# Attention as one stream of steps, with two pairs of score banks and one bank each for transposed weights and z

**Profiler page.** The page is one execution under the profiler, slowest core; times in us unless marked ns, Lnnn a source line. Parts: engine busy times, 40 slices in busy tenths (PEclk is TensorE's granted clock), DMA queues, the critical chain, the costliest instruction groups (busy, mean ns, idle before and its releaser), DMA issues.

```text
span 1334.7 us, 25788 instructions
## 1 busy us (share of the span) xinstructions
PE 1155.4 (87%) x8581; PEld 1049.6 (79%) x8581; DVE 741.4 (56%) x2073; ACT 472.9 (35%) x1019; POOL 440.5 (33%) x475
## 2 busy tenths in 40 slices
PE   1767999999999999999999999997952899999991
PEld 1656888988888888898798798795841799999990
DVE  4287344565565565665665665566541455555554
ACT  0433434344344244344344344342301333333330
POOL 5450212233533532632632632532622112212220
PEclk9877889699599599699699689787655999999995
DMA  8501000000000000000000000000007711111128
GB/s 180 97 24 43 10 1 9 1 4 15 19 2 18 19 2 18 18 0 18 18 0 18 18 0 10 18 2 9 19 12 195 194 35 41 39 41 39 41 80 239
DMA packets 62948, 52.26 MB, mean 39 GB/s; under 512 B 29071, under 2 KB 57220, under 8 KB 62869
## 3 DMA queue, kind: packets, MB, share of 16 engines
q1 hardware_dynamic: 42003, 35.90, 10.8%
q0 software_dynamic: 11024, 12.83, 3.7%
q10 hardware_dynamic: 9842, 2.57, 1.0%
HBM read 32.69 MB, written 18.48 MB: 38 GB/s over the span
## 4 chain that ended last, share of the span: by engine, by line
PE 78%; DVE 7%; DMA 6%; issue 4%; ACT 2%; ACTq 1%; POOL 1%; DVEq 1%; SPq 0%; POOLq 0%
PE bank L1371 13%; PE bank L1499 12%; PE s_pair L1551 9%; PE bank L1485 8%; PE bank L1563 6%; PE bank L1519 6%; PE s_pair L1417 5%; PE s_pair L1413 4%; PE bank L1462 3%; DMA y_d<-y_row,xt 2%; PE bank L1522 2%; PE bank L1468 2%; PE bank L1364 1%; PE bank L1509 1%; DVE score L1167 1%
## 5 line engine op out<-in xcount | busy, mean ns | idle before, releaser
L749 POOL TENSOR_TENSOR score<-score,smax 96x384 f32<-96x384 f32 x192 | 158.5, 827 | 278.8 <-DVE smax L1170 277.1
L1499 PE MATMUL bank<-v,eT 96*96 96x65 f32 (+1 forms) x1536 | 197.1, 275 | 0.0
L1499 PEld LDWEIGHTS bank<-v,eT 96*96 96x96 f32 x1536 | 193.2, 209 | 0.3
L917 ACT COPY eT<-bank 96x384 f32<-96x384 f32 x192 | 91.3, 475 | 228.8 <-PE bank L1485 228.7
L1551 PE MATMUL s_pair<-xT,w_now 96*128 96x128 f32 (+1 forms) x1296 | 156.5, 277 | 3.3 <-DVE w_now L484 1.8
L1551 PEld LDWEIGHTS s_pair<-xT,w_now 96*128 96x128 f32 (+1 forms) x1296 | 154.6, 194 | 3.9 <-DVE xT L1261 3.9
L803 POOL DMA_INDIRECT y_d<-y_row,xt x54 | 51.9, 961 | 242.5 <-DVE y_row L1284 242.5
L1485 PE MATMUL bank<-ident,score 96*96 96x96 f32 x768 | 127.5, 301 | 3.7 <-ACT score L921 3.7
L1563 PE MATMUL bank<-w_now,hidT 128*128 128x192 f32 x648 | 115.3, 328 | 0.0
L1170 DVE TENSOR_REDUCE smax<-score 96x4 f32<-96x384 f32 x192 | 105.5, 549 | 6.6
L921 ACT ACTIVATE score<-score 96x384 f32<-96x384 f32 x192 | 100.3, 522 | 19.7 <-POOL score L749 19.3
(11 more groups left out here) (238 smaller groups left out, 2065.6 us busy)
## 6 DMA issues: line engine op xcount, KB each, us to landing
experts_w<-in_L_ffn_w SPq DMA_DIRECT2D x16, 576.0 KB
xt<-xs_d SPq DMA_DIRECT2D x54, 97.0 KB, 1.9
r_d<-h_keep SPq DMA_DIRECT2D x8, 279.0 KB
txt_d<-txt_h SPq DMA_DIRECT2D x22, 84.0 KB, 1.7
h_in<-txt_d SPq DMA_DIRECT2D x8, 231.0 KB
last_r<-r_d SPq DMA_DIRECT2D x3, 576.0 KB, 6.7
last_ya<-y_d SPq DMA_DIRECT2D x3, 576.0 KB, 8.7
last_yb<-y_d SPq DMA_DIRECT2D x3, 576.0 KB, 7.3
```

Of the source, the lines that this page charges most:

```text
L749: pool.tensor_tensor(score[:, at], score[:, at], smax[:, at].unsqueeze(2).broadcast_to([SL, UH, SL]), ALU.subtract).then_inc(s["shifted"], 1)
L917: act.copy(eT[:, k % 2, :], t_bank[k % 2][0:SL, 0:UH * SL]).then_inc(s["et_out"], 1)
L1499: ins = pe.matmul(z_bank[k % 2][0:SL, h * w:(h + 1) * w], eT[:, k % 2, at * SL:(at + 1) * SL], v[:, g, u * UH + h, :], start=True, stop=True)
```

**Old kernel.**

| | us |
|---|---|
| time, median of 3 | 1347.15 (1340.83 to 1353.72) |
| profiled execution | 1336.44 |
| its span in the trace | 1334.7 |
| TensorE busy (matmul) | 1155.4, 87% |
| VectorE busy | 741.4, 56% |
| ScalarE busy | 472.9, 35% |
| GpSimd busy | 440.5, 33% |
| chain of waits: TensorE | 78% |

**Reference program.**

```python
# layer a: 12 heads of 64, causal
q, k, v = h @ W_Q + b_Q, h @ W_K + b_K, h @ W_V + b_V
z = softmax(where(causal, q @ k.T / sqrt(64), -inf)) @ v
h = z @ W_O + b_O                      # with layer norms and residuals around it
# layer b: 12 heads of 16, no mask
n = layernorm(h)
q, k, v = n @ qkv_w
x = h + (softmax(q @ k.T * 16 ** -0.5) @ v) @ proj_w + proj_b
# router and experts
h2 = layernorm(x)
logits = h2 @ gate_w + gate_b          # 8 experts, the two best of each token
out = x + sum(w_e * (gelu(h2 @ w1[e] + b1[e]) @ w2[e] + b2[e]))
```

**Change tried.** The bodies and their loop go. One stream of steps, fully unrolled, takes their place: each step begins one unit (layer a of sequence q and layer b of sequence q-3 in turn), and the work of the old front is spread over the steps, a table (`AFTER`) giving the step of each sequence's fills. The projections of group n+1 are done one in each step of group n. Layer norms 1 and 3 are done for each sequence; layer norms 1 and 2, which follow each other, are computed from the same statistics. There are two pairs of score banks, one bank each for transposes and z, and two banks for fills. Buffers for h, q, k, v and the rows that are scattered are double.

```diff
-RING = 4
-LAG_T, LAG_PV, LAG_PROJ = 3, 4, 6
+LAG_T, LAG_PV = 3, 4
+LAG_B = 3
+PER = 2 * UN
+ROUND = G * PER
+AFTER = {"zT": 9, "wo": 11, "yT": 13, "qk2": 14, "v2": 16, "z2T": 28, "pj": 30, "h2T": 33}
+NORM1, NORM3 = AFTER["wo"] + 1, AFTER["pj"] + 1
+GATE = PER * (G - 1) + AFTER["h2T"] + 1
+EX, RANK, SCATTER = GATE + 2, GATE + 4, GATE + 6
+RES, STATS0, NORM0 = 2, 14, 19
+STEPS = PER * (B - G) + SCATTER + TOPK * G
+def unit_at(t):
+    i, place = divmod(t, PER)
+    u, second = divmod(place, 2)
+    q = i - LAG_B * second
+    return ("ab"[second], q, u) if t >= 0 and 0 <= q < B else None
+def fills_of(t):
+    if t < 0:
+        return projections(0)
+    n, place = divmod(t, ROUND)
+    wide = []
+    if n + 1 < NG:
+        if place < 2:
+            wide = [("nT", n + 1, place)]
+        elif place < 2 + len(projections(0)):
+            wide = [projections(n + 1)[place - 2]]
+    own = []
+    for what, after in AFTER.items():
+        q = seq_at(t, after)
+        if q is not None:
+            own += [(what, q, 0), (what, q, 1)] if what == "zT" else [(what, q)]
...
+    return own[:1] + wide + own[1:]
@@
-        s_pair = psum("s_pair", [128, 2, 512])
-        banks = first_banks + [s_pair[:, k] for k in range(2)] + [psum(f"bank{k}", [128, 512]) for k in range(4, 8)]
+        s_pair0 = psum("s_pair0", [128, 2, 512])
+        middle_banks = [psum(f"bank{k}", [128, 512]) for k in range(4, 6)]
+        s_pair1 = psum("s_pair1", [128, 2, 512])
+        s_pairs = [s_pair0, s_pair1]
@@
-        t_bank, z_bank = banks[4:6], banks[6:8]
-        g_bank = banks[0:2] + z_bank
+        t_bank, z_bank = banks[4], banks[5]
+        g_bank = banks[0:2]
@@
-        def attn_bodies(eng, body):
-            for n in range(FIRST_FULL + 1):
-                body(Body(n, n))
-            with eng.Fori(FIRST_FULL + 1, LAST_FULL + 1) as i:
-                body(Body(FIRST_FULL, i))
-            for n in range(LAST_FULL + 1, NG + 2):
-                body(Body(n, n))
+        def attn_steps(step):
+            for at in range(-1, STEPS):
+                step(at)
@@ TensorE
-                at_least(pe, s["score_out"], b.units_before + k)
+                at_least(pe, s["score_out"], k - 1)
-                        to = s_pair[0:SL, r, j * SL:(j + 1) * SL]
+                        to = s_pairs[k % 2][0:SL, r, j * SL:(j + 1) * SL]
@@ TensorE, in a step: transposes, then times v, then the step's fills
+                    pe.wait_ge(s["exp_done"], k + 1)
+                    at_least(pe, s["et_out"], k)
+                    for h in range(UH):
+                        ins = pe.transpose(t_bank[0:SL, h * SL:(h + 1) * SL], score[:, k % 4, h, :], ident[0:SL, 0:SL])
...
+                    pe.wait_ge(s["et_out"], k + 1)
+                    at_least(pe, s["z_out"], k)
...
+                for label in fills_of(t):
@@ VectorE, in a step: scores and maximum, norms, z, then the step's fills
+                q = seq_at(t, NORM1)
+                if q is not None:
+                    dve.wait_ge(s["ln1_rstd"], q + 1)
+                    normalise(ln1, q, 1, y0[:, q % 2], h_res[:, q % (2 * G)]).then_inc(s["ln1_y"], 1)
+                    at_least(dve, s["n1pb_ready"], q - 1)
+                    normalise(ln1, q, 0, n1[:, q % 2], h_res[:, q % (2 * G)]).then_inc(s["ln1_n"], 1)
...
+                    elif what == "wo":
+                        bank, free = filled(dve, *label)
+                        dve.wait_ge(s["res_ready"], q + 1)
+                        dve.tensor_tensor(h_res[:, q % (2 * G)], bank[0:SL, 0:D], h_res[:, q % (2 * G)], ALU.add).then_inc(free, 1)
+                        evacuated(dve, *label)
+                        stats("ln1", ln1, h_res[:, q % (2 * G)], q)
+                        dve.tensor_scalar(ln1["var"][:, q % 2, 0:1], ln1["mv"][:, q % 2, 1:2], EPS, None, ALU.add)
+                        dve.tensor_scalar(ln1["var"][:, q % 2, 1:2], ln1["mv"][:, q % 2, 1:2], 1 + EPS, EPS * EPS, ALU.mult, ALU.add).then_inc(s["ln1_var"], 1)
```

More of the change, by code:

```diff
@@ L78, in at_least @@
         eng.wait_ge(sem, value)
[L81 to L106, removed]
@@ L109 @@
-RING = 4
-FIRST_FULL, LAST_FULL = 2, NG - 2
-LAG_T, LAG_PV, LAG_PROJ = 3, 4, 6
[L114 to L129, removed]
@@ L132, in posts_of @@
[L132 to L147, removed]
@@ L150, in front_of @@
[L150 to L158, removed]
@@ new lines, with seq_at, group_at, projections @@
+UNITS = {unit_at(t): t for t in range(STEPS) if unit_at(t)}
+ORDER = {unit: k for k, unit in enumerate(UNITS)}
+def seq_at(t, after):
+    q, rest = divmod(t - after, PER)
+    return q if rest == 0 and 0 <= q < B else None
+def group_at(t, after):
+    n, rest = divmod(t - after, ROUND)
+    return (n, rest) if 0 <= n < NG else (None, rest)
+def projections(n):
+    return [(w, n, c) for c in range(PAIRS) for w in "qk"] + [("v", n, g, h) for g in range(G) for h in range(2)]
+def fills_of(t):
[13 more added lines that the diff above has]
+            own += [(what, q, 0), (what, q, 1)] if what == "zT" else [(what, q)]
+    for what, after in (("gate", GATE), ("rank", RANK)):
+        n, rest = group_at(t, after)
+        if n is not None and rest == 0:
+            own += [(what, n)]
+    return own[:1] + wide + own[1:]
@@ L166, in program @@
+FILLS = {label: k for k, label in enumerate([("nT", 0, 0), ("nT", 0, 1)] + [label for t in range(-1, STEPS) for label in fills_of(t)])}
 def program(nc, t, out):
@@ L488, in half_count, with evacuated, filled @@
             return i * 2 + (p - lag) // 2
[L490 to L499, removed]
+        def evacuated(eng, *label):
+            eng.wait_ge(s[f"fill_free{FILLS[label] % 2}"], FILLS[label] // 2 + 1)
+        def filled(eng, *label):
+            eng.wait_ge(s["fill_done"], FILLS[label] + 1)
+            return g_bank[FILLS[label] % 2], s[f"fill_free{FILLS[label] % 2}"]
         def wait_apart(eng, sem, value):
@@ L796, in _, with step @@
-            attn_bodies(pool, body)
+            def step(t):
+                if t < 0:
+                    power("ln0", ln0, everything, G, 2)
+                    return
+                unit = unit_at(t)
+                if unit:
+                    k = ORDER[unit]
+                    pool.wait_ge(s["smax_done"], k + 1)
+                    pool.tensor_tensor(score[:, k % 4], score[:, k % 4], smax[:, k % 4].unsqueeze(2).broadcast_to([SL, UH, SL]),
+                                       ALU.subtract).then_inc(s["shifted"], 1)
+                q = seq_at(t, AFTER["wo"])
+                if q is not None:
+                    power("ln1", ln1, (slice(None), q % 2), 2, q + 1)
+                q = seq_at(t, AFTER["pj"])
+                if q is not None:
+                    power("ln3", ln3, (slice(None), q % 2, slice(0, 1)), 1, q + 1)
+                n, place = group_at(t, STATS0 + G - 1)
+                if place == 0 and n is not None and n + 2 < NG:
+                    power("ln0", ln0, everything, G, n + 3)
+                n, place = group_at(t, RES)
+                if n is not None and place % 2 == 0 and place < 2 * G:
+                    q = n * G + place // 2
+                    pool.wait_ge(s[f"h_loaded{n % 2}"], (n // 2 + 1) * 32)
+                    pool.tensor_tensor(h_res[:, q % (2 * G)], h_in[:, n % 2, q % G], bo_row[:], ALU.add).then_inc(s["res_ready"], 1)
+                q = seq_at(t, NORM1)
+                if q is not None:
+                    pool.wait_ge(s["ln1_n"], q + 1)
+                    if q >= G:
+                        evacuated(pool, "pj", q - G)
+                    pool.tensor_tensor(n1_pb[:, q % G], n1[:, q % 2], pb_row[:], ALU.add).then_inc(s["n1pb_ready"], 1)
+                q = seq_at(t, NORM3)
+                if q is not None:
+                    n, g = divmod(q, G)
+                    evacuated(pool, "pj", q)
+                    at_least(pool, s[f"r_stored{n % 2}"], n // 2 * 16)
+                    pool.tensor_tensor(r_out[:, n % 2, g], x2[:, q % 2], h_res[:, q % (2 * G)], ALU.add).then_inc(s["r_ready"], 1)
+                    pool.wait_ge(s["ln3_norm"], q + 1)
+                    at_least(pool, s[f"scattered{n % 2}"], n // 2 * (16 * TOPK * G))
+                    pool.tensor_copy(rows[:, n % 2, 1, g, 0:D], rows[:, n % 2, 0, g, 0:D]).then_inc(s["rows_copied"], 1)
+                n, place = group_at(t, SCATTER)
+                if n is not None and place < TOPK * G:
+                    g, choice = place // TOPK, place % TOPK
+                    if place == 0:
+                        pool.wait_ge(s["pos_ready"], n + 1)
+                        pool.wait_ge(s["rows_copied"], (n + 1) * G)
+                    pool.indirect_dma_start(out=xs_d, out_offset=bass.IndirectOffsetOnAxis(ap=posi[0:S, n % 2, choice, g:g + 1], axis=0),
+                                            in_=rows[0:S, n % 2, choice, g, :], in_offset=None).then_inc(s[f"scattered{n % 2}"], 16)
@@ L799, in scatter_rows @@
+            attn_steps(step)
             def scatter_rows(i, p):
```

(125 more changed lines are left out.)

595 lines of the change are left out of this document (254 added, 341 removed).

**Outcome.** Change in run time: +6.2%.

The changed kernel takes 1425.58 us (1421.93 to 1441.31, four runs); the kernel before took 1343.99 us beside it. The ratio is 1.062, with a 95% interval of 1.052 to 1.072: slower by 6%. A ratio is taken over a kernel's fast executions alone (one that is over 1.5% above the kernel's fastest counts in the median, but not in the ratio).

What follows compares the result with a forecast made beforehand. TensorE was taken to set attention's pace, slowed by its clock. Eight groups at 656 us plus 45 us for end and start, against 815 us, made attention 114 us shorter: 1232 us, range 1185 to 1290 us.

Steps and rivals of the forecast that it cites:

- If the drop goes, eight groups take 656 us: In attention: with TensorE's clock no longer falling, eight groups of 82 us each take 656 us.
- the drop: TensorE's clock falling to 0.51 for 28.0 us where front ends and steps begin, read as waits for one score-bank pair.
- TensorE's work: In attention: TensorE's work stays; a period is 86 us in full-clock time, less about 4 us idle.
- the 82 us of a group: One attention period of 105.0 us at clock 0.82, 86 us at full clock, less about 4 us idle.
- The end: Serial routing and scatters after the last group: 65.0 us before, estimated 45 us with the start, one sequence deep.
- VectorE's load: In each attention group: layer norms per sequence add some 5 us to VectorE's 61.77 us busy.
- close but still behind TensorE: VectorE, with waits within its chains, takes perhaps 72 to 75 us of a group's 82 us.
- The way to the other side: Single banks and VectorE's in-order chains keep the clock near 0.51; groups 110 us and more, about 1390 us; slower 0.08.

**Why the prediction was wrong.**

**What is the main cause of the measured outcome?** The time that TensorE spends at the lower of its two clock levels. In attention it went from 294 to 466 us, which costs 86 us, and attention became 80 us longer; its full-clock time (length times granted clock) is 669 us before and 663 us after. What brings it about is shown for one place. In each full group the stream puts the router's chain of 28 dependent small operations, with layer norms of single sequences, into five steps of VectorE, which takes its operations in the order of the program; TensorE then waits 1.16 us and a second spell at the lower level follows. With nothing but the router's operations spread over 17 steps in place of 5, the changed kernel took 1331.46 us in place of 1425.58. That 94 us is more than the whole loss of 82 us, because it made the part up to the last projection faster than before (590 us, against 639 before and 679 after). The other place is behind the last projection of layer a, where no step has one any more: 177 us before, 217 us after, and still 220 us with the router spread. With the banks of before put back it took 201 us in one execution, so up to 16 of these 40 us may be the single banks; for the rest the cause is open.

**The step that failed: "If the drop goes, eight groups take 656 us."** It rested on the reading that the clock falls because TensorE waits for VectorE to empty the one pair of score banks. With the banks of the change (a second pair for scores, one bank each for transposes and z) put into the kernel before, and nothing else, the clock still fell at that place (0.51 from 440 to 464 us), now behind a wait of 1.01 us for the first exponentials, and the kernel took 1.2% longer. The wait that the trace named was the last of several while a chain of engines fills. The drop was then taken to be gone in the stream, with no look at what the stream puts in front of each unit on VectorE. It did not go (a spell of 28 us at 0.50 from 549 us on, in each group), and a second one was added (25 us at 0.54 from 588 us on).

**Was TensorE's work right?** In total yes, group by group no. The sum held 656 us for the groups and 45 us for the ends, the latter at about half the clock, together some 680 us of full-clock time; 663 us were measured. But the 82 us of a group were 86 us less the idle time of one stretch of 105 us. Three groups of the kernel before in a row show 88 us each (311 x 0.85 / 3), and so does the group of 116.3 us at 0.76 after the change, with 4.0 us of idle time still in it:

```profile
334.00:645.00 311.00, 296.87 (x2318) 264.99 (x2320) 188.93 (x595) 125.40 (x274) 127.03 (x133) 0.85 0.05 12
```

Even in the fastest kernel, with the router spread and matmuls added for nothing, the 184 us that ran at a clock of 1.00 are a little less than two groups; less an estimated 4 us of added matmuls in each, that is 88 us or a little more again. So had the drop gone as forecast, a full group would have given 16 us less than its 103.7 us of before, and not 23. That the total is near all the same is luck: the first group, which has one layer only, holds less. (The sum also gives 1233 us and not 1232, from the 1347.15 us of before.)

**The end** was put at 45 us in place of 65.0, since it was to be one sequence deep. The router still goes by groups of four sequences (one gate, one rank and one round of scatters for each group), and the last unbroken spell at the lower level, first before and then after, is as long as it was:

```profile
942.00:1031.00 89.00, 47.78 (x285) 42.70 (x284) 32.27 (x117) 15.37 (x32) 32.72 (x32) 0.50 0.31 75
...
1030.00:1116.00 86.00, 39.52 (x218) 34.29 (x219) 31.58 (x121) 11.41 (x24) 31.20 (x33) 0.50 0.39 91
```

**Was VectorE's load right?** As a sum, yes: 67.14 us busy in a group, where 61.77 and some 5 were forecast, and it never set the pace by its total (67 of 88 us). But "close but still behind TensorE" is a statement on averages. What mattered was a few steps in 24 in which VectorE had about all that it could do: 4.79 of 5.00 us busy ahead of one fall, 8.96 of 11.00 us ahead of the other.

**The way to the other side** was named in the prediction, and half of it was what happened: VectorE's in-order chains make TensorE wait, and the gaps hold the clock down. Its condition was too strong (the lower level throughout; at a mean clock of 0.76 it was 56 of the 116.3 us of a group) and its time of 1390 us too short, since a group of 116.3 us is longer than the 110 us it gave and the end became 40 us longer. With a chance of 0.08 for a slower kernel it was rated too low: the trace of before showed a fall behind about 2.5 us of scattered waits, and the change adds chains of such waits. The other half, the single banks, was at most about a quarter of the loss: with the banks of before put back into the stream the kernel still took 1410.95 us, and waited 1.42 us for scores where it had waited 1.16 us for z.

**How far the long runs of wide matmuls matter** stayed open. That spreading the projections took away the runs that lift the clock looked like a good explanation. With all the projections of a group in one step the kernel was slower still, 1514.06 us, with waits up to 2.27 us and a fall for every sequence; with four runs of five it took 1378.36 us in its one execution, 47 us less than the changed kernel. Whether a projection helps in a step as cover under which VectorE catches up, or as wide work, these runs do not tell apart.

**What to carry to other kernels.**

Before merging stages into one stream, list for each step what the in-order engine beside TensorE must do, and compare the fullest step, not the mean, with TensorE's time in that step at full clock; cut chains of small dependent operations into pieces that fit, and put them where TensorE has wide work. This is what took 94 us off here. Compare kernels by length times granted clock as well as by time: if the product is the same and the time is not, look for the waits ahead of each fall (here 0.3 to 1.2 us), not for added work. Look at the steps without a projection (here four in each group, and all of those behind the last projection): in the kernel with the router spread, nearly all that was left of the loss of clock stood there or right behind. And take the time of a repeated group from several in a row, not from one stretch.

**What the runs showed of the hardware that was not expected.**

- A wait of 1.16 us, in a stretch in which TensorE is otherwise busy (10.16 of 11.00 us), was followed by some 23 us at the lower level. At half the clock those 23 us cost about 12 us, ten times the length of the wait.
- A clock that has fallen can stay down for 23 to 30 us although TensorE is busy 98% of that time (27.42 of 28.00 us, 24.49 of 25.00 us). It came back behind twelve matmuls of 192 columns and six of 384 in a row (574.00 to 579.96 us); with the projections in runs of five there was less time at the lower level (323 us in place of 466, one execution).
- Work for nothing can make a kernel faster: 168 matmuls that add 30 us of full-clock time took 30 us off the kernel.
- The same program at the same place did not always lose the clock: with the router spread, one group had no more than a dip of 4 us (432 us) and the next a spell of 30 us (508 us), with a wait of 0.43 us at the same place in both. What decides between the two is open.
